# Normalised context rows turned by transposing DMAs instead of by TensorE, and the work moved around them

### Which function is being tuned?

```python
def _L0_xattn_ref(slots, P, Wq, Wk, Wv, gru..., slot_norm_w, input_norm_w):
    Pn = rmsnorm(P, input_norm_w)
    k_proj, v_proj = Pn @ Wk.T, Pn @ Wv.T
    for _ in range(3):
        q_proj = rmsnorm(slots, slot_norm_w) @ Wq.T
        attn = softmax(einsum('bkd,bmd->bkm', q_proj, k_proj) * SCALE, axis=-2)
        attn = attn / (sum(attn, axis=-1) + EPS)
        slots = gru_cell(einsum('bkm,bmd->bkd', attn, v_proj), slots, ...)
    return slots

def _L1_xattn_ref(x, context, Wq, Wkv, Wo, ln_g, ln_b):
    ctx = _layernorm(context, ln_g, ln_b)      # the rows that the change turns
    ...
    sim = einsum('bhid,bhjd->bhij', q, k) * scale
    out = einsum('bhij,bhjd->bhid', softmax(sim), v)
    return out @ Wo

x = x + tanh(g_xattn[0]) * _L0_xattn_ref(_layernorm(x), ctx, ...)
x = x + tanh(g_ffn[0])   * _L0_ffn_ref(_layernorm(x), ...)
x = x + tanh(g_xattn[1]) * _L1_xattn_ref(_layernorm(x), ctx, ...)
x = x + tanh(g_ffn[1])   * _L1_ffn_ref(_layernorm(x), ...)
```

### What does the change do?

The 51 turns on TensorE and their copies are gone. SyncE issues 13 transposing DMAs instead, each for four tiles (the last for three) with both parts, once the low parts of its tiles are written. ScalarE writes the fp32 form right after the high part, into one of two buffers that lie in the space of the feed-forward's weights; GpSimd keeps only the subtraction. The larger load of the weights waits for the last low part and for the joined weights' sum. The second attention waits for all 13 DMAs.

```diff
 @block.sync
             opening.load(sp, a)
             joins.load(sp, a)
+            for g in range(G):
+                lo, hi = GT * g, min(GT * g + GT, UT)
+                sp.wait_ge(nl_ready, hi)
+                sp.dma_start_transpose(k.n_t[:, lo:hi, :, :].rearrange("p t a n -> p (t a) n"),
+                                       k.n_rows[:, lo:hi, :, :].rearrange("p t a d -> p (t a d)")).then_inc(k.n_turned, 16)
+            sp.wait_ge(joins.sum_ps, 1)
+            sp.wait_ge(nl_ready, UT)
             sp.dma_start(k.w0[:, 0:Joins.FIRST, :], a["ffn0_w"][:, 0:Joins.FIRST, :]).then_inc(k.ld_w0, 16)
-            sp.wait_ge(joins.sum_ps, 1)
             sp.wait_ge(joins.ps_ready, len(Joins.ROUNDS))
...
 @block.tensor
-                def turn_ln(n):
-                    pe.wait_ge(nl_ready, n + 1)
...
-                    pe.matmul(ps[:, ln_bank(it), 0:P], k.n_rows[:, n, 0, :], k.ident_h[:, :], start=True, stop=True)
-                    pe.matmul(ps[:, ln_bank(it), P:2 * P], k.n_rows[:, n, 1, :], k.ident_h[:, :], start=True, stop=True).then_inc(nt_ps, 1)
...
-                    pe.wait_ge(nt_done, sum(LN_COUNT[:it + 1]))
                     pe.wait_ge(opening.w_copied, 2)
+                    if it:
+                        pe.wait_ge(joins.const_copied, 1)
...
 @block.scalar
                         act.activation(k.n_rows[:, n, 0, :], k.rows[:, n, 0:D], ACT.Identity, bias=k.lnm[:, n:n + 1],
                                        scale=k.lnr[:, n:n + 1]).then_inc(nh_ready, 1)
+                        if n >= 2:
+                            act.wait_ge(nl_ready, n - 1)
+                        act.activation(n32[:, n % 2, :], k.rows[:, n, 0:D], ACT.Identity, bias=k.lnm[:, n:n + 1],
+                                       scale=k.lnr[:, n:n + 1]).then_inc(n32_ready, 1)
...
 @block.gpsimd
-                    pool.tensor_scalar(n32[:, :], k.rows[:, n, 0:D], k.lnr[:, n:n + 1], k.lnm[:, n:n + 1],
-                                       ALU.mult, ALU.add).then_inc(n32_ready, 1)
+                    pool.wait_ge(nh_ready, n + 1)
                     pool.wait_ge(n32_ready, n + 1)
-                    pool.wait_ge(nh_ready, n + 1)
-                    pool.tensor_tensor(k.n_rows[:, n, 1, :], n32[:, :], k.n_rows[:, n, 0, :], ALU.subtract).then_inc(nl_ready, 1)
+                    pool.tensor_tensor(k.n_rows[:, n, 1, :], n32[:, n % 2, :], k.n_rows[:, n, 0, :], ALU.subtract).then_inc(nl_ready, 1)
...
 @block.vector
-                def turned_ln(n):
-                    dve.wait_ge(nt_ps, n + 1)
-                    dve.tensor_scalar(k.n_t[:, n, :, :], ps[:, ln_bank(it), 0:2 * P].rearrange("p (a n) -> p a n", a=2),
-                                      1.0, None, ALU.mult).then_inc(nt_done, 1)
...
 cross_attention, tensor
             pe.wait_ge(q0h_done, 1)
+            pe.wait_ge(k.n_turned, 16 * G)
```

More of the change, by code:

```diff
@@ L115, in build @@
         k.o_const = k.sb("o_const", [P, D])
+        k.n_turned = k.sem("ctx_ln_turned")
         k.norm_sems = [k.sem(f"own_norm_{n}") for n in ("root", "row", "turned", "ready", "dve")]
@@ L156, in __init__ @@
         free = k.w0[:, self.FIRST:CH0, :].rearrange("p c n -> p (c n)")
+        self.spare = k.w0[:, 0:self.FIRST, :].rearrange("p c n -> p (c n)")
         self.wv_t, self.wo, self.wk_t, self.wq_t = (
@@ L699, in slot_attention @@
     den = k.sb("slot_den", [P, 2, TT], FP32, scope)
-    n32 = k.sb("ctx_ln_f32", [P, D], FP32, scope)
     s_ready, nb_ready, exp_done, el_ready, rec_ready, vh_ready, vl_ready, vl_last, pv_done, m_dve, v32_ready = (
@@ L705, in slot_attention @@
     el_dve, el_pool = k.sem("sm_el_dve"), k.sem("sm_el_pool")
-    n32_ready, nh_ready, nl_ready, nt_ps, nt_done = (
-        k.sem(f"cn_{n}") for n in ("n32", "nh", "nl", "nt_ps", "nt_done"))
+    n32_ready, nh_ready, nl_ready = (k.sem(f"cn_{n}") for n in ("n32", "nh", "nl"))
     u_dve, u_act, ut_ps, ut_sb, r_ps, z_ps, n_ps, r_ready, z_ready, zh_ready, rh_ready, n_ready, g_dve, own_turned = (
         k.sem(f"sg_{n}") for n in ("u_dve", "u_act", "ut_ps", "ut_sb", "r_ps", "z_ps", "n_ps", "r", "z", "zh", "rh", "n", "dve", "own_turned"))
-    joins, opening = Joins(k, scope), Opening(k, scope, sq)
+    joins = Joins(k, scope)
+    opening = Opening(k, scope, sq)
+    n32 = joins.spare[:, 0:2 * D].rearrange("p (b d) -> p b d", b=2)
     ACC = 4
@@ L724, in slot_attention @@
     LN_ROWS = ({10 + 2 * n: n for n in range(LN_EARLY)}, {UT * n // (UT - LN_EARLY): LN_EARLY + n for n in range(UT - LN_EARLY)}, {})
[L725 to L728, removed]
     def own_only(it):
@@ L762, in ln_row @@
         return LN_ROWS[it].get(j)
[L764 to L768, removed]
+    AWAKE_BANK = 5
     with nc.Block() as block:
@@ L866, in values @@
                     ins.then_inc(pv_done, 1)
-                def turn_ln(n):
-                    if n is None:
-                        return
-                    pe.wait_ge(nl_ready, n + 1)
[L872 to L875, removed]
-                    pe.matmul(ps[:, ln_bank(it), 0:P], k.n_rows[:, n, 0, :], k.ident_h[:, :], start=True, stop=True)
-                    pe.matmul(ps[:, ln_bank(it), P:2 * P], k.n_rows[:, n, 1, :], k.ident_h[:, :], start=True, stop=True).then_inc(nt_ps, 1)
                 def zero_sums():
@@ L924, in _ @@
                             values(j - 1)
-                        turn_ln(ln_turn(it, j))
                         if j >= UT - 3 and j != UT - 1:
-                            pe.wait_ge(nt_done, UT)
-                            keep_awake(k, pe, ln_bank(it), 3 if j < UT else AWAKE_LAST)
+                            keep_awake(k, pe, AWAKE_BANK, 3 if j < UT else AWAKE_LAST)
                 else:
@@ L938, in _ @@
                             scores(j + LEAD)
-                        if not it and (j in opening.TURNS or j in opening.SLOTS or j == opening.WVI_STEP or ln_turn(it, j) is not None):
+                        if not it and (j in opening.TURNS or j in opening.SLOTS or j == opening.WVI_STEP):
                             opening.bank_free(pe, j)
-                            if sum(step < j for step in LN_STEPS[0]):
-                                pe.wait_ge(nt_done, sum(step < j for step in LN_STEPS[0]))
                             opening.tensor_step(pe, j)
-                        turn_ln(ln_turn(it, j))
                 if not own:
-                    pe.wait_ge(nt_done, sum(LN_COUNT[:it + 1]))
                     pe.wait_ge(opening.w_copied, 2)
+                    if it:
+                        pe.wait_ge(joins.const_copied, 1)
                     gate(GH, 2, 1, True, True, True)
@@ L1028, in _ @@
                             rows_high(j - 1)
-                        turned_ln(ln_turn(it, j - 3))
                 else:
@@ L1080, in ln_low @@
                         return
-                    if n >= 1:
-                        pool.wait_ge(nl_ready, n)
-                    pool.wait_ge(opening.ln_scaled, opening.chunk_of(n) + 1)
-                    pool.tensor_scalar(n32[:, :], k.rows[:, n, 0:D], k.lnr[:, n:n + 1], k.lnm[:, n:n + 1],
-                                       ALU.mult, ALU.add).then_inc(n32_ready, 1)
+                    pool.wait_ge(nh_ready, n + 1)
                     pool.wait_ge(n32_ready, n + 1)
-                    pool.wait_ge(nh_ready, n + 1)
-                    pool.tensor_tensor(k.n_rows[:, n, 1, :], n32[:, :], k.n_rows[:, n, 0, :], ALU.subtract).then_inc(nl_ready, 1)
+                    pool.tensor_tensor(k.n_rows[:, n, 1, :], n32[:, n % 2, :], k.n_rows[:, n, 0, :], ALU.subtract).then_inc(nl_ready, 1)
                 for j in range(UT):
@@ L1168, in scaled @@
                         joins.dve_const(dve)
-                    turned_ln(ln_turn(it, j - 2))
                     dve.wait_ge(rec_ready, n0 + j + 1)
```

### What did one profiled run look like?

One profiled execution on the slowest core, in us unless ns is written; L12 is line 12 of the kernel. 1 busy time (PEld: TensorE's weight loads), 2 busy tenths in 40 slices (PEclk: granted clock), 3 DMA queues, 4 the chain that ended last, 5 costly groups with the idle time before them and its releaser, 6 DMA issues. The chain is left out here.

```text
span 817.0 us, 17268 instructions; the slowest of 8 cores (815.1 to 817.0 us)
## 1 busy us (share of the span) xinstructions
PE 796.7 (98%) x6127; PEld 488.0 (60%) x6147; DVE 561.6 (69%) x1214; ACT 574.7 (70%) x1231; POOL 510.5 (62%) x616
## 2 busy tenths in 40 slices
PE   7999999999999999999999999999999999999998
PEld 3677777755777777545545666555444444444458
DVE  5999888757888888689994587874765466421133
ACT  4677777666666566689995667668667766788861
POOL 3988988825888888347870066556555555566630
PEclk9999999999999999999999999999999999999999
DMA  8800000000000000020005300000000000000000
GB/s 204 233 2 1 2 2 2 2 1 1 2 1 2 2 2 2 2 103 2 1 2 193 118 1 2 1 1 1 2 1 0 1 1 1 1 1 0 1 1 4
DMA packets 10821, 18.42 MB, mean 23 GB/s; under 512 B 1008, under 2 KB 9968, under 8 KB 10224
## 3 DMA queue, kind: packets, MB, share of 16 engines
q1 hardware_dynamic: 10736, 17.32, 7.1%
HBM read 17.25 MB, written 0.07 MB: 21 GB/s over the span
## 5 line engine op out<-in xcount | busy, mean ns | idle before, releaser
L1813 POOL TENSOR_TENSOR x_exps_lo<-x_exps,x_exps_hi 128x512 f16<-128x512 f32 (+2 forms) x204 | 188.6, 929 | 160.1 <-ACT x_exps L1796 132.2
L1113 POOL TENSOR_TENSOR slot_exps_lo<-slot_exps 128x1024 f16<-128x1024 f32 (+1 forms) x102 | 189.1, 1854 | 39.7 <-ACT slot_exps L1015 38.7
L1146 DVE TENSOR_REDUCE slot_mx<-ps 128x1 f32<-128x1024 f32 x153 | 186.2, 1217 | 10.3 <-PE ps L821 7.8
L1795 ACT ACTIVATE x_exps_hi<-ps 128x512 bf16<-128x512 f32 (+2 forms) x255 | 131.0, 514 | 77.9 <-PE ps L1725 74.7
L1015 ACT ACTIVATE slot_exps<-ps,slot_nb 128x1024 f32<-128x1024 f32 x153 | 168.6, 1102 | 5.1 <-DVE slot_nb L1149 3.6
L1836 DVE TENSOR_REDUCE run_max<-ps 128x1 f32<-128x512 f32 (+1 forms) x208 | 130.2, 666 | 45.2 <-PE ps L1697 43.3
L1796 ACT ACTIVATE x_exps<-ps 128x512 f32<-128x512 f32 (+2 forms) x255 | 129.9, 510 | 0.0
L1021 ACT ACTIVATE slot_vh<-ctx_rows,slot_rec 128x129 f16<-128x129 f32 x153 | 61.5, 403 | 93.0 <-DVE slot_rec L1157 93.0
L819 PE MATMUL ps<-slot_qh,ctx_rms_t_hi 128*128 128x512 f16 x302 | 114.6, 380 | 2.8 <-ACT slot_exps L1015 2.5
L820 PE MATMUL ps<-slot_ql,ctx_rms_t_hi 128*128 128x512 f16 x302 | 114.5, 379 | 0.0
L821 PE MATMUL ps<-slot_qh,ctx_rms_t_lo 128*128 128x512 f16 x302 | 114.5, 379 | 0.0
(11 more groups left out here) (267 smaller groups left out, 1289.1 us busy)
## 6 DMA issues: line engine op xcount, KB each, us to landing
ffn_w<-in_ffn_w SPq DMA_DIRECT2D x1, 6144.0 KB, 22.3
ffn_w<-in_ffn_w SPq DMA_DIRECT2D x1, 2176.0 KB, 13.4
ffn_w<-in_ffn_w SPq DMA_DIRECT2D x1, 2048.0 KB, 8.7
ctx_rows<-in_ctx SPq DMA_DIRECT2D x2, 512.0 KB, 6.9
ctx_rows<-in_ctx SPq DMA_DIRECT2D x1, 1024.0 KB, 9.5
ctx_rows<-in_ctx SPq DMA_DIRECT2D x1, 896.0 KB, 10.5
ffn_w<-in_wv_t SPq DMA_DIRECT2D x1, 512.0 KB, 7.2
ffn_w<-in_wo SPq DMA_DIRECT2D x1, 512.0 KB, 8.4
```

The lines of the kernel that those rows point to most:

```text
L1113: pool.tensor_tensor(el[:, q, at], e[:, q, at], top(e[:, q, at]), ALU.subtract).then_inc(el_ready, 1)
L1146: m_chain(dve.tensor_reduce(mx[:, q, :], ps[:, b:b + 2, :], AX.XY, ALU.max))
L1795: act.activation(eh[:, u % R, 0:w], ps[:, u % NSB, 0:w], ACT.Exp).then_inc(high_exp, 1)
L1813: pool.tensor_tensor(el[:, q, 0:w], e[:, q, 0:w], eh[:, q, 0:w], ALU.subtract).then_inc(pool_low, 1)
```

### How long did it take before?

| | before |
|---|---|
| median of 3 runs | 818.12 us |
| profiled execution, its time / its span on the slowest core | 818.77 us / 817.0 us |
| granted TensorE clock, all cores | 1.00 |
| busy: TensorE / VectorE / ScalarE / GpSimd | 796.7 / 561.6 / 574.7 / 510.5 us |
| TensorE busy between 210 and 280 us (second pass) | 70.0 of 70 us |
| VectorE / ScalarE / GpSimd busy there | 60.6 / 43.6 / 61.7 of 70 us |
| DMA traffic by the queues, whole span | 18.42 MB |

### Did it help?

New time over old: 1.0103, so slower.

| | before | after |
|---|---|---|
| time | 818.1 us | 826.5 us |
| ratio to before, 95% interval | | 1.0103 [1.0085, 1.012] |
| profiled execution, its time / its span | 818.77 / 817.0 us | 826.47 / 824.7 us |

The changed kernel is about 1% slower. All times are of executions in which no die ran at a reduced clock; with the others included the changed kernel's median would read 837.57 us.

A forecast was written before the change was run, and what follows sets the result against it. TensorE was taken to bound the second pass. From 818.1 us, less 4.7 for its 43 turns, less 0.4 for the third pass, plus 0.8 for new TensorE stalls, came 813.8 us, range 811.8 to 818.0.

The forecast's parts named there:

- TensorE bounds the second pass: Second pass: TensorE is never idle in the middle, so 43 turns removed at 0.11 us each save 4.7 us.
- ScalarE had 1.0 us of waiting a step: ScalarE before `slot_vh`: 51.3 us of waiting in about 50 steps, so 51 more tiles of 0.48 us each fit.
- 0.8 us of new TensorE stalls over both passes: First two passes: ScalarE's added tiles move the next exponential by about 0.4 us, costing TensorE 0.8 us in sum.
- GpSimd, freed of 0.50 us a row, gives most of it back: GpSimd, freed of 0.50 us a row, makes up most of the exponential's 0.4 us delay in the rests.
- VectorE's copies mostly filled its wait for `slot_vh`: VectorE: its 43 copies mostly filled waiting time, so removing them adds nothing to the sum.
- 13 transposes and the later load cost nothing: DMA queues: 13 transposes over some 250 us and a 22.3 us weight load cost nothing if transposes take under some 20 us.
- The strongest way to a slower time: DMA queue: 13 transposes of 35 us each delay weights or turned rows, some 920 us; any slowdown over 0.2% had chance 0.12.
- the milder one: ScalarE's extra tile stalls each of 51 steps by 0.2 us: 5 us more, 823 us; no chance of its own.
- The third pass gains 0.4 us: Third pass: 8 turns removed, where VectorE and ScalarE set the pace about as much as TensorE; 0.4 of at most 0.9 us.

### Why was the prediction wrong?

The prediction was 813.8 us, faster; measured were 826.5 us against 818.1, about 1% slower. The main cause is the place of one activation: ScalarE writes the fp32 form of the layer-normed rows ahead of the next exponential, and moving the same activation behind that exponential takes the kernel from 826.5 to 813.4 us (GpSimd's subtraction, which needs it, moved with it). Put alone into the kernel before, with TensorE still turning, the activation gives 826.5 us too.

- **TensorE bounds the second pass, a turn is worth 0.11 us and 43 are worth 4.7 us.** The price of a turn was nearly right, 0.096 us. With the fp32 form behind the exponential, the kernels with and without the turns differ by 4.1 us in the second pass, 3.8 us in the time (817.26 against 813.44). But a saving on TensorE counts only while TensorE sets the pace. In the changed kernel another ring does, and the turns' removal was worth 0.3 us.
- **ScalarE had 1.0 us of waiting a step, so its new work fits, at 0.8 us of new TensorE stalls over both passes.** This is the step that failed. The 0.39 us delay of the exponential was named, but priced with ScalarE's idle time, which stood after the exponential; the new work stood before it. It went in full into a ring of four links: exponential, rests on GpSimd, `slot_vl` on VectorE (held until GpSimd's instruction ends) and then the maximum and the reciprocal, `slot_vh` on ScalarE and the next exponential. At the place read in the first pass this ring went from 5.44 to 5.83 us for two steps, where TensorE needs 5.54 with its other transposes. In place of 0.8 us the placement cost 13 us, measured by moving the activation behind the exponential. ScalarE's waiting before `slot_vh` was part of the ring, not slack: it waited for VectorE, which had waited for GpSimd, which had waited for ScalarE's exponential.
- **GpSimd, freed of 0.50 us a row, gives most of it back.** It could not. In the changed kernel GpSimd waited for the delayed exponential (0.59 us in one ring of the first pass), and its subtraction waited 15.1 us in all for ScalarE's fp32 form in the second pass. With the fp32 form put back on GpSimd the kernel took 817.3 us, with it on ScalarE behind the exponential (and the subtraction a step later) 813.4 us, so moving this work off GpSimd is worth 3.8 us once its place on ScalarE is right; how much of that is the later subtraction was not tried.
- **VectorE's copies mostly filled its wait for `slot_vh`, so their removal adds nothing.** Borne out in the main: without them that wait doubled, from 12.2 to 24.3 us between 195 and 325 us. What it left out is that `slot_vl` is then held longer by GpSimd: with the fp32 form put back on GpSimd it took 773 ns on average there, against 634 ns in the kernel before.
- **13 transposes and the later load cost nothing if a transpose takes under 20 us.** Right: a transpose landed 3.1 us after its issue, and no compute engine waited for it or for the load. But the 22.3 us that were read for the load are those of another one, of 6144 KB, issued at 436.4 us; the load that moved has 2176 KB and took 13.4 us in the kernel before and 11.8 us in the changed one. The conclusion doesn't hang on it. The strongest way to a slower time that was named, 35 us a transpose and 920 us, did not occur; the milder one, a stall of 0.2 us for every tile and 823 us, is the one that happened, and larger. Per tile the loss is 13 / 51 = 0.25 us.
- **The third pass gains 0.4 us.** It lost 0.6 us, and about as much in every kernel without TensorE's turns (75.2 to 75.3 us against 74.7 to 74.8 with them). It is one step of the changed kernel near 371 us, which takes 2.19 instead of 1.60 us:

```profile
369.92 0.44 POOL L1082 TENSOR_TENSOR slot_vl<-slot_v,slot_vh 128x129 f16<-128x129 f32 x1 [0.20 <-ACT slot_vh L1002]
369.94 0.55 DVE L1135 TENSOR_TENSOR slot_exps_lo<-slot_exps 128x128 f16<-128x128 f32 x1 [0.22 <-issue]
...
370.42 1.21 DVE L1121 TENSOR_REDUCE slot_mx<-ps 128x1 f32<-128x1024 f32 x1
```

VectorE's rests start 0.22 us late, for which the profile shows no wait, and so fall behind the start of a GpSimd instruction; they take 0.55 us instead of 0.27, and the maximum behind them is late. This happened to one of the 25 such instructions of the pass in each of the five kernels without turns and to none in the three with them. Why the start is late was not tried.

How far the hold of VectorE carries the loss was tried in the second pass: with `slot_vl` reading one operand from an idle strip of PSUM (which leaves the low parts of the scaled rows out) it took 351 ns instead of 866 and the pass fell from 142.9 to 138.6 us; with the exponential on time it is 135.1. So about 4.3 us of 7.8 go through the hold, and the remaining 3.5 us were not divided further; 3.0 us of waits of TensorE's weight loads for the rests are seen beside them, against 0.2 us with the exponential on time. For the first pass the split was not measured.

### What carries over to other kernels?

Idle time of an engine is slack only where the new work can stand in it: ask which instruction comes next on that engine, who waits for it, and whether that engine's own wait hangs on the answer. Before moving work onto an engine that "waits a lot", write down the ring through its waits and its length beside the bottleneck's; here 5.44 against 5.54 us left almost nothing, and placing the same work one instruction later made a loss of 1% a gain of 0.55%. And price a saving on the bottleneck only up to the next ring.

### What did the runs show of the hardware?

In these runs a VectorE instruction with two SBUF inputs was held by a running GpSimd instruction until that one ended. In the first two passes, all 60 long `slot_vl` (above 0.5 us) of the kernel before, and all 63 of the changed kernel, began while a GpSimd instruction was running; each ended 0.14 to 0.16 us after it. Unhindered the same instruction took about 0.35 us, held it took 1.38 us in a ring of the first pass and 1.98 us at most. The profile counts the hold as busy time of VectorE and not as a wait. The same instruction with one input in PSUM was never held: 351 ns on average, 46 times, 45 of them begun while a GpSimd instruction was running.

The Trainium skill, SBUF — State Buffer, section "Who interferes with whom", says that a DVE instruction with two SBUF inputs contends with a GpSimd instruction that reads SBUF, and that one with at most one SBUF input, outside the 2-port modes, does not. The Trainium skill, SBUF — State Buffer, section "Summary: rules for kernel authors", says that of two such instructions the second to issue blocks until the first finishes. These traces agree, but for starts that nearly coincide: in the kernel before, two `slot_vl` that began 0.04 us after a GpSimd instruction took 0.36 us and were not held, while that one took 0.56 us instead of 0.49.

With GpSimd's rests cut in two, 16 long `slot_vl` were let in between the halves. So the hold mostly lasts for one instruction and not for a burst; but three others were held on through the next piece or two, two of which had begun in the last 0.1 us of the one before. The two halves took 0.22 us more than the whole.

A transposing DMA between SBUF buffers, 128 x 1024 fp16 elements in eight blocks, landed 3.1 us after its issue (2.7 to 4.7 in the changed kernel), and 13 of them spread over the two passes moved no compute time that these runs can show: with the fp32 form behind the exponential, the first pass, beside which the first four of them ran, took 140.4 us with them and 140.4 without.
